# Token chunks: the next chunk's turned rows and first up product ahead of the A products

## What was changed

In TensorE's step, `turn_xq(e)` and `up(e, 0)` move ahead of `a_products(c)`; they stood behind the A products and behind `first(c, 0)`. In ScalarE's step, `x_turned(e)` moves ahead of the four `a_high`.

```diff
@@ ScalarE
             def step(c, e, g):
-                if c is not None:
-                    a_high(c, 0)
-                    a_high(c, 1)
-                    a_high(c, 2)
-                    a_high(c, 3)
                 if e is not None:
                     x_turned(e)
                 if c is not None:
+                    for q in range(4):
+                        a_high(c, q)
                     silu(c, 0)
@@ TensorE
             def step(c, e, g):
+                if e is not None:
+                    turn_xq(e)
+                    up(e, 0)
                 if c is not None:
                     a_products(c)
-                if e is not None:
-                    turn_xq(e)
-                if c is not None:
                     first(c, 0)
-                if e is not None:
-                    up(e, 0)
                 for s in range(1, FT):
                     if c is not None:
                         first(c, s)
```

## The computation

```
# quantized FFN (inner size 1024)
h = gelu(bitlinear158(x, w1)); x = x + tanh(g) * bitlinear158(h, w2)
# summary block
x = x + tanh(g) * layernorm_affine(layernorm(x) + summary)
# expert FFN (F = 896, 8 experts of rank 32, the two best of each token)
base1 = x @ W1.T;  base3 = x @ W3.T
a1_all = x @ A1;   a3_all = x @ A3          # all experts at once
for k in range(2):                          # the token's k-th expert e
    x1 = base1 + (a1_all masked to e) @ B1;  x3 = base3 + (a3_all masked to e) @ B3
    x2 = silu(x1) * x3
    out = out + (x2 @ W2.T + lora2(x2, A2, B2, e)) * rw[:, k]
x = x + tanh(g) * out
```

## Where the time went without the edit

| | before |
|---|---|
| median of 3 runs | 1442.93 us |
| profiled execution, own time | 1446.0 us |
| its span in the trace | 1444.0 us |
| TensorE matmuls, busy | 1221.1 us (85%) |
| VectorE, busy | 971.7 us (67%) |
| ScalarE, busy | 740.2 us (51%) |
| GpSimd, busy | 641.5 us (44%) |
| mean granted TensorE clock | 0.941 |

### One profiled run, no edit

How to read it: one execution, slowest core, us unless ns; L and a number is a source line. 1 busy time by engine, 2 the same in 40 slices (tenths; PEclk the granted TensorE clock), 3 DMA queues, 4 the chain that set the end, 5 groups by cost and what they waited for, 6 DMA issues and landing times.

```text
span 1444.0 us, 24354 instructions
## 1 busy us (share of the span) xinstructions
PE 1221.1 (85%) x8932; PEld 584.0 (40%) x8932; DVE 971.7 (67%) x1786; ACT 740.2 (51%) x1262; POOL 641.5 (44%) x886
## 2 busy tenths in 40 slices
PE   1788788888884335999999999998998998999988
PEld 0232233333322123445445445445445445445435
DVE  6887688889714664576676686586586577467334
ACT  1587677888783133742642642643652652552221
POOL 6554656665323130471462362363364254254141
PEclk9998899999996556999999999999999999999999
DMA  6767877776522000000000000000000000000000
GB/s 176 191 174 243 226 200 203 198 201 185 156 70 104 15 15 1 1 15 16 1 15 15 1 15 1 16 15 1 16 15 1 15 16 1 15 16 1 15 0 15
DMA packets 73783, 93.73 MB, mean 65 GB/s; under 512 B 12097, under 2 KB 50498, under 8 KB 73410
## 3 DMA queue, kind: packets, MB, share of 16 engines
q1 hardware_dynamic: 72370, 85.62, 21.2%
q10 hardware_dynamic: 1296, 6.55, 1.5%
HBM read 60.70 MB, written 30.41 MB: 63 GB/s over the span
## 4 chain that ended last, share of the span: by engine, by line
issue 26%; POOL 23%; PE 9%; DVE 4%; ACT 1%; POOLq 0%; DVEq 0%
PE X L1327 7%; POOL weighted L865 6%; POOL mixed L871 6%; POOL weighted L860 5%; POOL hq L889 2%; POOL x L917 2%; POOL sm L849 1%; PE Y L1460 1%; DVE x L1210 1%; ACT d L1000 1%; DVE st L1065 1%; DVE d L1204 1%; POOL sm L844 1%; PE Y L1452 1%; POOL sm L846 0%
## 5 line engine op out<-in xcount | busy, mean ns | idle before, releaser
L599 DVE TENSOR_REDUCE neg_max<-s 128x4 f32<-128x1024 f32 x256 | 300.3, 1212 | 60.8 <-PE s L636 60.2
L548 ACT ACTIVATE probs<-s 128x512 f32<-128x512 f32 x512 | 280.5, 604 | 70.8 <-PE s L631 67.3
L1327 PE MATMUL X<-a_masked,area 128*128 128x512 bf16 x1344 | 303.8, 379 | 0.0
L631 PE MATMUL s<-area 50*128 50x256 bf16 x1024 | 181.8, 287 | 51.0 <-DVE neg_max L599 14.0
L636 PE MATMUL s<-area 48*128 48x256 bf16 x1024 | 181.1, 299 | 35.4 <-DMA area<-parts_scratch 24.6
L1327 PEld LDWEIGHTS X<-a_masked,area 128*128 128x128 bf16 x1344 | 130.2, 98 | 152.1 <-DVE gated L1076 1.5
L1327 PE MATMUL X<-xT_hi,area 128*128 128x512 bf16 x576 | 173.3, 383 | 18.4 <-DVE gated L1076 18.4
L860 POOL TENSOR_TENSOR weighted<-gated,rw_rows 128x512 f32<-128x512 f32 x56 | 70.9, 1266 | 259.2 <-issue 150.7
L939 ACT ACTIVATE sil<-X 128x512 f32<-128x512 f32 x112 | 66.8, 597 | 226.8 <-PE X L1327 226.8
L660 PE MATMUL pv<-probs,area 128*32 128x256 f32 x2048 | 174.2, 414 | 0.3 <-ACT probs L548 0.3
L1076 DVE TENSOR_TENSOR gated<-sil,X 128x512 f32<-128x512 f32 x112 | 76.9, 687 | 135.3 <-ACT sil L939 134.2
(11 more groups left out here) (190 smaller groups left out, 2050.3 us busy)
## 6 DMA issues: line engine op xcount, KB each, us to landing
area<-parts_scratch SPq DMA_DIRECT2D x128, 192.0 KB
parts_scratch<-parts SPq DMA_DIRECT2D x32, 384.0 KB, 5.5
pv_scratch<-pv_sb SPq DMA_DIRECT2D x32, 256.0 KB
parts_scratch<-parts SPq DMA_DIRECT2D x32, 128.0 KB, 6.8
area<-in_values_dram SPq DMA_DIRECT2D x16, 256.0 KB, 6.0
area<-pv_scratch SPq DMA_DIRECT2D x16, 256.0 KB
area<-inverse_scratch SPq DMA_DIRECT2D x16, 256.0 KB
h<-summaries SPq DMA_DIRECT2D x32, 128.0 KB
```

Of the source, the lines that this page charges most:

```text
L548: nc.scalar.activation(probs[:, i % PROBS, :, :].rearrange("p a q -> p (a q)"), s2[:, place_of_head[i] % 3, :], ACT.Exp, scale=SCALE).then ...
L599: nc.vector.tensor_reduce(neg_max[:, T % 2, :, h, :], s1[:, 2 * (n % 2):2 * (n % 2) + 2, :].rearrange("p b (m l) -> p b m l", m=2), AX.X, ...
L631: last = nc.tensor.matmul(s2[:, r % 3, k * D:(k + 1) * D], second[rows2, 1, k * P:(k + 1) * P], second[rows2, 0, :], start=True, stop=True)
L1327: last = mm(out, lhs[a], rhs[b], start=start and i == k == 0, stop=stop and 3 * i + k == n - 1, skip_group_check=True)
```

## Timing with the edit

New time over old: 1.0106, so slower.

The change makes the kernel slower: 1461.64 us median of 4 runs (1455.45 to 1465.39) against 1443.71 us (1441.45 to 1448.01). The ratio is 1.0106 with a 95% interval of 1.0075 to 1.0137, or +15 us (11 to 20). A second series of the same kernel gave 1.0106 again (1.0050 to 1.0163).

What follows compares the result with a forecast made beforehand. TensorE was taken to bound the kernel where the change acts, busy 92.6 of 98 us of one token-stage stretch. Seven steps of 1.15 us uncovered copy wait add 8 us to 1442.9, giving about 1451 us, range 1446 to 1456.

Steps and rivals of the forecast that it cites:

- uncovered copy: TensorE, between turn and up product: idles during ScalarE's 1.02 us copy, formerly covered by A products; 8 us over seven steps.
- the sum: Seven of nine steps hold a chunk's expert work and the next chunk's turn: 7 x 1.15 = 8 us.
- The wait: TensorE before the up product: idles 1.1 to 1.2 us, with the up product starting near 1012.9.
- ScalarE's high halves: ScalarE, after the copy: high halves don't wait longer, since the copy is done before the first A product ends.
- the z of the next chunk: Before the turn of z: the 2.64 us wait follows from TensorE's own later products and moves with them.
- The way to a faster kernel: Earlier up product brings next chunk's z sooner; 2.64 us wait vanishes in seven steps: 1432.5 us; chance of faster 0.05.
- shifts as a whole: TensorE after the up product: A products, high halves, masks and W products all move later together; no further cost was given.

## Review

### Why the prediction was wrong

The prediction was 1451 us (1446 to 1456), slower by 8 us for an uncovered copy; the measured median is 1461.6 us, and the ratio to the kernel before, 1.0106 (1.0075 to 1.0137), makes about 15 us. The direction and the main cause were right; the size was too small, above all because the sum had no term for TensorE's clock.

The main cause of the measured outcome is that TensorE waits for ScalarE's copy of the turned rows in each of the seven steps that the change touches. The turn, the copy and the up product follow each other with nothing else in TensorE's program between them, so TensorE idles 1.10 us before each up product, which the A products used to cover. In the profiled execution this makes 9.0 of the 12.9 us by which the token stage grew. With only the up product put back behind the A products, the wait is gone and the kernel is where it was (1446.2 us, ratio 1.0019, 0.9986 to 1.0052); with the copy done twice, a step at full clock grows by a further 0.91 us (1467.9 us in all, ratio 1.0151, 1.0088 to 1.0214).

Point by point:

- The wait was forecast as 1.1 to 1.2 us and measured as 1.10 us. A step grew by 1.28 us, not by the 1.15 us of the sum: beside the wait there are 0.18 us, most of which come from the end of the turn. Before, the next product started 0.45 us after the turn began; the turn alone takes 0.61 us, and now nothing is started behind its last matmuls. Over seven steps this is 9.0 us instead of 8. The Trainium skill, "TensorE: Matmul & The Clock Gate", section "Single matmul latency", gives a constant part of about 166 ns in the latency of a single matmul at the high clock; the 0.18 us of the trace are near it.
- That ScalarE's high halves would not come later against the A products was right: the first one starts 1.49 us after the A products begin, where it was 1.50 us before. It waits for its A product; the copy had long ended. With the copy still ahead of the high halves the kernel took its old time as soon as the up product was moved back.
- That the z of the next chunk would not come sooner against TensorE's products was right too: the wait before the turn of z (TensorE's turning of that z, late in the step) is 2.63 us before and after. The way to a faster kernel that the prediction named, in which this wait vanishes, did not arise.
- The step that failed is that what comes later "shifts as a whole", at no price of its own. The waits did shift so, but TensorE's clock did not answer them alike. At the wait of 2.63 us before the turn of z, from 0.6 us before its end to 1.4 us after it, the granted clock falls in some steps from full (2.4 GHz) to half (1.2 GHz), which costs 1.3 to 1.75 us each time. It fell in three of seven steps before, and in five and seven of seven in two executions of the changed kernel; in the first of these the falls cost 2.7 us more than before. Half clock also lasted longer in the first step of that execution, which grew by 2.42 us, 1.1 us more than the wait explains; in the other the first step grew by 1.35 us, hardly more than the wait. Together the token stage took 12.9 and 15.4 us more in the two traces, which agrees with the 15 us (11 to 20) of the times.
- The share of the clock was shown by taking it away. With z turned one down product later in both kernels the wait before it is 0.34 us, no step shows a fall, and the same change then costs 8.6 us of the token stage in the traces, close to the 8 us that were forecast. The times of this pair (1435.4 and 1431.0 us) agree with that but are too scattered to fix it.

What makes the falls more frequent in the changed kernel is not settled. With a step of 110.07 us (the kernel before, and the up product put back) two traces had three falls each, never in consecutive steps; with a step of 111.37 us two traces had five and seven, most of them in consecutive steps. But with the copy done twice, a step of 112.28 us and the same wait before the turn of z, there were only two falls there, beside four at the wait for the copy, so a longer step alone doesn't give more of them. The same 2.63 us wait did and did not let the clock fall within one execution. The Trainium skill, "TensorE: Matmul & The Clock Gate", Part 1, says that the window over which the chip watches TensorE is free-running and does not start anew with a kernel. The traces agree with that in so far as equal waits fare differently; that the longer step moved the waits against such a window was not tested. The mean granted clock, 0.938 over eight runs of the changed kernel and 0.944 over 26 of the kernel before, covers the attention stage too, and says only that the loss is not peculiar to the two traces.

### What to carry to other kernels

On an engine that runs without gaps, putting a producer, another engine's copy and the consumer back to back can cost the whole copy each time (here 1.28 us a step for a copy of 1.01 us); start the producer early, but leave work between it and the consumer that is at least as long as the copy. Here the early turn was harmless and only the early consumer cost. When a busy TensorE has waits like those of 2 and 2.6 us here, look at the granted clock step by step, since how often it falls there can differ between two versions of a kernel, and between two executions of one; and read such a difference from the stage's own start, not from the whole span.

### What the runs showed of the hardware

A wait of TensorE of 2.63 us after dense matmuls let the clock fall in some steps and not in others, with the same instructions around it: 2, 3, 3, 5 and 7 of seven in five traces. Waits of about 2 us before the up product did so in four of the six steps that began at full clock, waits of 1.10 us there in none, and with waits of 0.34 and 0.51 us at the turns of z and of the routing there was no fall in any of the steps compared. Taking the 2.63 us wait out of the kernel before made it faster by 1.0% (ratio 0.9898, 0.9876 to 0.9920); in the traces the larger part of that is the wait itself, 1.82 us a step, and the smaller part the falls.

The attention stage, whose code no kernel here changes, ends at a different time in every execution: the first turn of the rows comes between 494.97 and 504.98 us and the first turn of z between 546.94 and 556.95 us, each 10 us apart, as much as the main effect of this change.
